# Row sums woven between the edge products and messages in the last layer of a graph network kernel

## The edit

In a slot the sub-chunks no longer stand behind the half's work but between its pieces. The functions `edge_half` are cut in two on each engine, and a new function `slot` puts the parts in order (in the diff below its copies are ACT's, PE's and DVE's, in this order):

- PE: sub-chunk 0, groups 0 and 1 of the half, sub-chunk 1, groups 2 and 3, sub-chunk 2.
- ACT: the turned copies of the node rows, store 0, messages 0 and 1, store 1, messages 2 and 3, store 2.
- DVE: the four spreading scans, sub-chunk 0, sub-chunk 1, source numbers and places, sub-chunk 2.
- SP: node rows, sub-chunk 0, edge features, sub-chunks 1 and 2.

```diff
+ROWS_IN = 2
...
+        def row_buffer(n0):
+            return (n0 - SUBS_A * part_of(n0)) % ROWS_IN
...
-                        b = n0 % 2
-                        sp.wait_ge(scanned, i * (4 * per) + (4 * n0 + 4))
+                        b = row_buffer(n0)
+                        sp.wait_ge(scanned, i * (4 * per) + (4 * (n0 + 4 - ROWS_IN)))
...
+                    def load_slot(i, c0, h, per, n0, subs):
+                        load_nodes(i, c0, h)
+                        if subs:
+                            load_sub(i, per, n0)
+                        load_features(i, c0, h)
+                        for k in range(1, subs):
+                            load_sub(i, per, n0 + k)
...
+            def messages(i, c0, h, ks, first=False):
+                if 0 in ks and not first:
                     act.wait_ge(scat[h], i * (16 * JE) + 16 * JE * c0)
-                for k in range(NH):
+                for k in ks:
...
+            def slot(i, c0, h, per, n0, subs):
+                turn_nodes(i, c0, h)
+                for k in range(subs):
+                    store_sub(i, per, n0 + k, n0 + k + 1 != SUBS_A)
+                    if k < 2:
+                        messages(i, c0, h, (2 * k, 2 * k + 1))
...
+                    def slot(i, c0, h, per, n0, subs):
+                        for k in range(subs):
+                            turn_sub(i, per, n0 + k)
+                            if k < 2:
+                                edge_groups(i, c0, h, (2 * k, 2 * k + 1))
...
-            dve.sem_inc(scanned, 8)
+            dve.sem_inc(scanned, 12)
...
+            def slot(i, c0, h, per, n0, subs):
+                expand_nodes(i, c0, h)
+                for k in range(subs):
+                    sum_sub(i, per, n0 + k, n0 + k + 1 != SUBS_A)
+                    if k == 1:
+                        name_places(i, c0, h)
...
+                done(dve.tensor_copy(mask_a, ends_f[:, 1, :]))
+                done(dve.tensor_copy(mask[:, :], ends_f[:, 3, :]))
...
-                with s.loop(SUBS_B // 2 - 1, SUB_DONE * 2) as i:
-                    for k in range(2):
-                        sum_sub(i, 2, SUBS_A + k)
+                with s.loop(SUBS_B // PER_CHUNK, SUB_DONE * PER_CHUNK) as i:
+                    for k in range(PER_CHUNK):
+                        sum_sub(i, PER_CHUNK, SUBS_A + k)
```

More of the change, by code:

```diff
@@ L78 @@
 FULL = SUBS_A // PER_CHUNK
+ROWS_IN = 2
+assert SUBS_A % 2 == 0 and PER_CHUNK % ROWS_IN == 0
 assert CA % 2 == 0 and CA + 1 + FULL + 1 == CH and (SUBS_A - FULL * PER_CHUNK) == 4
@@ L453, in build @@
         xs_scan = sem("xs_scan")
-        sr_in = [sem(f"sr_in{b}") for b in range(2)]
+        sr_in = [sem(f"sr_in{b}") for b in range(ROWS_IN)]
         prev_ok = sem("prev_ok")
@@ L542, in part_of, with rows_landed @@
             return 0 if n0 < SUBS_A else 1
+        def row_buffer(n0):
+            return (n0 - SUBS_A * part_of(n0)) % ROWS_IN
+        def rows_landed(i, per, n0):
+            part = part_of(n0)
+            r = row_buffer(n0)
+            before = len(range(r, SUBS_A, ROWS_IN)) * part
+            return i * (16 * per // ROWS_IN) + 16 * (before + (n0 - SUBS_A * part) // ROWS_IN + 1)
         def sorted_rows(part):
@@ L878, in _ @@
                 pool.wait_ge(sum_out, 16 * CH * (l + 1) + 16)
-                gather_ends(l, l, sums[l], got[l], end_i)
+                gather_ends(l, l, sums[l], got[l], end_i, fx)
         @block.scalar
@@ L1080, in _, with turn_nodes @@
             act.wait_ge(hi_in, 16)
-            def edge_half(i, c0, h, first=False):
+            def turn_nodes(i, c0, h):
                 act.wait_ge(xs_scan, i * 8 + (8 * c0 + 4 * h + 4))
@@ L1123, in store_sub @@
                               SO[:, b]).then_inc(so_out[b], 16)
-            edge_half(0, 0, 0, True)
-            edge_half(0, 0, 1, True)
+            def slot(i, c0, h, per, n0, subs):
[4 more added lines that the diff above has]
+                        messages(i, c0, h, (2 * k, 2 * k + 1))
+            for h in range(2):
+                turn_nodes(0, 0, h)
+                messages(0, 0, h, range(NH), True)
             with act.Fori(1, CA + 1) as i:
                 for h in range(2):
-                    edge_half(i, 0, h)
+                    turn_nodes(i, 0, h)
+                    messages(i, 0, h, range(NH))
             repeat_flags(0, 0, 0)
@@ L1132, in _ @@
                 for h in range(2):
-                    edge_half(i, CA + 1, h)
-                    for k in range(PER_CHUNK // 2):
-                        store_sub(i, PER_CHUNK, PER_CHUNK // 2 * h + k)
+                    slot(i, CA + 1, h, PER_CHUNK, PER_CHUNK // 2 * h, PER_CHUNK // 2)
             for h in range(2):
[L1137 to L1140, removed]
+                slot(0, CH - 1, h, 0, FULL * PER_CHUNK + 2 * h, 2)
             repeat_flags(0, 0, SUBS_A)
[L1142 to L1146, removed]
+            with act.Fori(0, SUBS_B // PER_CHUNK) as i:
+                for k in range(PER_CHUNK):
+                    store_sub(i, PER_CHUNK, SUBS_A + k)
+            for k in range(SUBS_B // PER_CHUNK * PER_CHUNK, SUBS_B):
+                store_sub(0, 0, SUBS_A + k, k + 1 < SUBS_B)
             def copy_u(g):
@@ L1323, in _, with edge_groups @@
                 if l == GINE:
[L1324 to L1327, removed]
+                    def edge_groups(i, c0, h, ks):
+                        if 0 in ks:
+                            pe.wait_ge(xs_scan, i * 8 + (8 * c0 + 4 * h + 8))
+                            pe.wait_ge(ea_in[h], i * 16 + (16 * c0 + 16))
+                        for k in ks:
                             j0, j1 = SUMS * k, min(SUMS * (k + 1), JE)
@@ L1694, in edge_half, with name_places @@
                 dve.tensor_copy(HE[:, 1 - h, 0, :], XS[:, :, JE]).then_inc(he_carry, 1)
+            def name_places(i, c0, h, first=False):
+                at = i * J + (c0 * J + h * JE)
                 if not first:
@@ L1752, in end_part @@
                          op0=ALU.mult, op1=ALU.add))
-                dve.wait_ge(scanned, 4 * last + 8)
+                dve.wait_ge(scanned, 4 * last + 12)
                 settle()
@@ L1764, in end_part @@
                 done(dve.tensor_copy(cont_t[:, :], ps[:, 7, 0:P]))
-                done(dve.tensor_copy(e_a[:, 0:D], SOT[1][:, :, JE]))
+                done(dve.tensor_copy(e_a2, SOT[1][:, :, JE]))
                 settle()
@@ L1783, in gine_edges @@
                 dve.sem_inc(loop_ok, 1)
-                edge_half(0, 0, 0, True)
-                edge_half(0, 0, 1, True)
+                for h in range(2):
+                    expand_nodes(0, 0, h)
+                    name_places(0, 0, h, True)
                 with s.loop(CA, 2, 1) as i:
                     for h in range(2):
-                        edge_half(i, 0, h)
+                        expand_nodes(i, 0, h)
+                        name_places(i, 0, h)
                 begin_part(0)
```

114 lines of the change are left out of this document (56 added, 58 removed).

## The computation

```python
message = relu(node_feats[dst] + edge_feats)          # one row of 64 for each edge
message_reduce = segment_sum(message, src, 12500)     # added up by SOURCE
h = (1.0 + eps) * node_feats + message_reduce
x = layernorm(h @ W1 + b1) * ln_g + ln_b
out = relu(x) @ W2 + b2
```

## The kernel as it stood

| | |
|---|---|
| median of 3 runs | 22360.2 us (22357.6 to 22364.76) |
| the profiled execution's own time | 22356.81 us |
| its span, first to last instruction | 22354.9 us |
| PE busy | 6185.8 us (28%) |
| DVE busy | 10637.6 us (48%) |
| ACT busy | 4934.9 us (22%) |
| POOL busy | 16332.7 us (73%) |
| first scatter into `by_src` starts | at 17463.7 us |
| last scatter into `by_src` starts | at 21835.7 us |

### Its profile

The page is one execution under the profiler, slowest core; times in us unless marked ns, Lnnn a source line. Parts: engine busy times, 40 slices in busy tenths (PEclk is TensorE's granted clock), DMA queues, the critical chain, the costliest instruction groups (busy, mean ns, idle before and its releaser), DMA issues.

```text
span 22354.9 us, 183416 instructions
## 1 busy us (share of the span) xinstructions
PE 6185.8 (28%) x31504; PEld 4156.0 (19%) x31504; DVE 10637.6 (48%) x10292; ACT 4934.9 (22%) x4756; POOL 16332.7 (73%) x17120
## 2 busy tenths in 40 slices
PE   2000000020000001222222256666664233334665
PEld 1000000010000001122222245555553011111112
DVE  2444444424444443556656658888886111112446
ACT  1222222222222222111111122222221111112332
POOL 6777777677777776777777767777777777777554
PEclk9999999999999999666666655555555666666776
DMA  6322222232222222222222222222221222222443
GB/s 198 84 78 78 83 77 78 74 103 79 82 77 78 82 77 56 57 61 61 65 61 61 64 87 64 60 64 60 60 64 50 84 77 77 77 78 103 181 178 131
DMA packets 881683, 1847.82 MB, mean 83 GB/s; under 512 B 432005, under 2 KB 466725, under 8 KB 853193
## 3 DMA queue, kind: packets, MB, share of 16 engines
q0 software_dynamic: 547328, 572.64, 12.2%
q10 hardware_dynamic: 96224, 721.35, 8.2%
q1 hardware_dynamic: 237545, 548.88, 7.5%
HBM read 1010.83 MB, written 929.36 MB: 87 GB/s over the span
## 4 chain that ended last, share of the span: by engine, by line
POOL 67%; issue 23%; PE 3%; DMA 3%; DVE 2%; ACT 1%; ACTq 0%; SPq 0%; POOLq 0%; DVEq 0%
POOL region L748 55%; POOL by_src L840 10%; DMA region<-by_src 2%; PE ps L1341 1%; DVE region L1721 1%; POOL q_rel L812 1%; PE ps L1331 1%; PE ps L1288 1%; PE ps L1333 0%; POOL h_edge L824 0%; PE ps L1290 0%; POOL q_one L812 0%; ACTq L904 0%; DVE region L1690 0%; ACT region L1116 0%
## 5 line engine op out<-in xcount | busy, mean ns | idle before, releaser
L748 POOL DMA_INDIRECT region<-table,idx x12688 | 11973.6, 944 | 3936.9 <-issue 3876.5
L840 POOL DMA_INDIRECT by_src<-region,idx x3224 | 3125.1, 969 | 1263.3 <-issue 991.8
L1376 PE MATMUL ps<-ident,region 128*68 128x128 f32 (+1 forms) x3 | 1.3, 444 | 7982.8 <-DVE region L2246 7982.8
L2170 DVE TENSOR_TENSOR region<-ps,region 128x248 f32<-128x248 f32 (+1 forms) x156 | 74.5, 478 | 3899.6 <-DMA region<-table,idx 3899.6
L1968 DVE TENSOR_TENSOR region<-ps,region 128x2048 bf16<-128x2048 f32 x833 | 1845.7, 2216 | 17.1 <-DVE region L1962 7.9
L1232 PE MATMUL ps<-region 98*128 98x128 f32 x6448 | 1658.5, 438 | 319.3 <-DVEq L2045 192.6
L975 ACT COPY region<-region 128x4216 f32<-128x4216 f32 (+1 forms) x156 | 1182.3, 7579 | 2478.1 <-DVE region L2216 2478.1
L1331 PE MATMUL ps<-region,ident 128*128 128x512 f32 (+1 forms) x832 | 798.4, 1053 | 2808.4 <-ACT region L1096 1535.8
L1232 PEld LDWEIGHTS ps<-region 98*128 98x128 f32 x6448 | 1456.3, 330 | 406.6 <-DVEq L2045 269.4
L1376 PEld LDWEIGHTS ps<-ident,region 128*68 128x68 f32 (+1 forms) x3 | 0.5, 152 | 7983.5 <-DVE region L2246 7983.5
L2126 DVE TENSOR_TENSOR_SCAN region<-region,ps 128x1008 f32<-128x1008 f32 x624 | 1382.9, 2244 | 10.7
(11 more groups left out here) (313 smaller groups left out, 16405.5 us busy)
## 6 DMA issues: line engine op xcount, KB each, us to landing
sums<-region ACTq DMA_DIRECT2D x104, 2232.0 KB
row_list<-table SPq DMA_DIRECT2D x13312, 0.3 KB
region<-table,idx POOLq DMA_INDIRECT x12688
row_list<-table SPq DMA_DIRECT2D x6656, 0.3 KB
row_list<-table SPq DMA_DIRECT2D x6656, 0.2 KB
sums<-region ACTq DMA_DIRECT2D x52, 2046.0 KB
region<-by_src SPq DMA_DIRECT2D x104, 1007.5 KB, 5.3
h_edge<-zeros_d SPq DMA_DIRECT2D x208, 496.0 KB
```

The lines of the kernel that those rows point to most:

```text
L748: pool.indirect_dma_start(out=to, out_offset=None, in_=table, in_offset=bass.IndirectOffsetOnAxis(ap=index, axis=0)).then_inc(s, 16)
L840: pool.indirect_dma_start(out=by_src, out_offset=bass.IndirectOffsetOnAxis(ap=idx[:, h, j:j + 1], axis=0), in_=MSG[:, h, j, :], in_offset= ...
```

## Forecast, written ahead of the run

POOL bounds the first scatter stretch but waits in the mixed one; shorter slots make it the bound again. 22356.8 - 263.6 + 0.3 = 22093.5 us, plus 3.4 for the median: 22097 us, range 22082 to 22165.

## Timing with the edit

Change in run time: -1.2%.

The changed kernel takes 22090.94 us (median of 4 runs, 22089.76 to 22093.7), the kernel before 22358.9 us beside it: a ratio of 0.988, 95% interval 0.9863 to 0.9897. Forecast were 22097 us and 22082 to 22165.

The account below looks back on a forecast made before the run.

Parts of the forecast that it names:

- The bound: Scatter phase: POOL bounds its first stretch, not the mixed one; the change removes its 271.2 us of waits, gaining 263.6 us.
- The slot: Mixed stretch, one round of half plus sub-chunks: 9.45 + 6.2 + 7.2 + 4.8 + 7.2 + 2.8 = 37.6 us, under POOL's 39.5.
- The loads: SP's new order, first sub-chunk's rows ahead of edge features: cost taken as nothing; bounds nothing and 9.84 us per load.
- What is queued behind what: ACT's wait for the landed half now precedes message 0; 33.4 us to the next message 0, under 39.5, so not self-feeding.
- The late places: DVE writes target places some 25 us into the slot instead of 9; POOL needs them a half (39.5 us) later.
- Part B: Sub-chunk loop after the last scatter: moves earlier as a whole; its changed loop turns cost 0, at most 3 us either way.
- The two mask copies: Before the layer, two more DVE copies of 98 columns, about 0.15 us each, on the path to the first scatter: +0.3 us.
- the 3.4 us: Whole kernel: added to the summed 22093.5 us because the median of the runs lay that far above the profiled execution.
- Rival A: Slots: row loads become the bound; 22 us lost at 9.84 us a load (22119), 175 at 12.7 (22272); chance 17%.
- Rival B: Slots: PE at half clock makes a slot 63.0 us, time 22674; decides for slower from a 50.8 us slot; chance 5%.
- The number of slots: Mixed stretch: both clock and row-load prices multiplied each slot's excess over POOL's 39.5 us by 26 slots.
- "some 30 us" in hand: Scatter phase: the part of the slots' total excess over POOL's pace that its half of work in hand absorbs, some 30 us.

## Looking back

### Why the prediction was right

*The bound.* That POOL would be the bound again without a break is what the trace shows: 1.2 us of waits for ACT in place of 271.2, and 263.8 us gained in the scatters against 263.6.

*The slot.* 37.6 us was the sum over ACT, DVE and PE, and 37.4 was measured with POOL out of the way. Its main terms held: sub-chunk 0 is turned under cover (doubling it did not reach the time), and sub-chunks 1 and 2 are on the path (doubling them adds 7.0 and 7.1 us a slot, for 7.2). PE was to be busy 32.6 us of 39.5; over 22 slots it was busy 33.2.

*The loads.* Taken as nothing. In the changed kernel a row load lands 5.5 us after its issue in the median, and DVE's flag compare waited for rows once in the mixed stretch, 6.4 us at its beginning. So no part of the time came from them.

*What is queued behind what.* The wait for the landed half does stand ahead of message 0 (8.00 us in the row above), with PE's pause of 2.96 us behind it, and did not feed on itself. From one message 0 to the next the prediction had 33.4 us of work in POOL's 39.5, so 6.1 to wait; from 20600 to 21500 ACT waited

```profile
ACT region L1123 <- DMA by_src<-region,idx: 146.3, 23, 13.9
```

that is 6.4 us a slot. The late places cost the changed kernel nothing, as was said; what they take from POOL's half in hand shows only where the slot is longer than 39.5.

*Part B and the copies.* Part B unchanged, right. The two mask copies were to add 0.3 us; the layer began 1.5 us earlier, which is less than executions differ by (17462.2 and 17468.6 in two traces of the changed kernel), so this term is not shown.

*The 6 us between forecast and result.* The profiled execution took 22091.63 us where the sum had 22093.5. The rest is the 3.4 us by which the median of before lay above its profiled execution; here it lay 0.7 below. That part of the sum was chance.

*Rival A*, row loads as the bound, is refuted for two buffers in the slots: at 234 GB/s and a slot of 37.4 us DVE waits for none. The rival drew on what the Trainium skill says about DMA engines that take turns between queues ("DMA: Bandwidth & Descriptors", "Queues, rings and completion order"). No run here separates such a sharing from anything else; a row load took 5.4 us in the median at 173 GB/s and 5.5 at 215.

*Rival B*, PE's clock. It did not come: the granted clock of the mixed stretch rose from 0.76 to 0.84, with PE busy for 77% of it and not 61%. Of its size the two kernels with doubled turns tell something, since they make PE's part longer by other means: at 51.5 us a slot the time is that of the kernel before or a little less. With 24 slots and some 31 us in hand the rival decides for slower from 39.5 + (264 + 31) / 24 = 51.8 us a slot (an estimate), not from 50.8.

*The mis-sized terms.* The number of slots in the prices of both rivals, 26 for 24, although the last two have two sub-chunks only; it changed no forecast. The "some 30 us" in hand had no working beside them. They came out at 30 and 32 with the late places and at some 46 with early ones, so that they fitted was in part luck. In the experiments, the loads alone were expected to bring 110 us and brought 71.

Not settled: why the row load ahead of the features took 7.40 us in the run with the new order of loads alone, and not 5.4. That is where its missing microsecond a slot lies, but no run tells what held the load up.

### What to carry to other kernels

When two streams of work share engines and one engine further on sets the pace, sum up the chain of one round and compare it with that engine's round. It is enough to bring the chain under it, and here the smallest edit that does so, one call moved on PE, gave the whole gain. Look in each engine's rows for the piece that waits for nothing but stands behind something that waits, and move that first. And what a longer queue costs has to be counted only from the round in which the work in hand is used up.

### What the runs showed of the hardware

The fp32 matmuls of this layer hardly noticed the clock. In the changed kernel two of 512 columns took 20692.82 - 20690.93 = 1.89 us from start to start, at a granted clock of 0.50; with sub-chunk 0 turned twice, where PE came without a pause, two took 20694.37 - 20692.65 = 1.72 us at 1.00. Half the clock cost 10% in this pair. In part B of the changed kernel the granted clock is 0.77 and a turned sub-chunk takes 7.3 us; with three buffers PE works without a break:

```profile
21580.00:21780.00 200.00, 198.83 (x224) 47.38 (x224) 148.50 (x222) 121.73 (x83) 92.59 (x98) 0.99 0.79 291
```

At a clock of 0.99 it takes 7.1 us.

The indirect transfers on POOL kept their pace: in the changed kernel a scatter took 968 ns on average while the DMA engines moved 77 GB/s and 971 while they moved 215, with a gap of 0.3 us in both.
